# Unblocked patch copies, expert-tile lists worked out on partitions, and a reordered attention loop in an early-fusion transformer layer

### What does this kernel compute?

```python
patches = X.reshape(B, C, 8, 28, 8, 28).transpose(0, 2, 4, 1, 3, 5).reshape(B, 64, 2352)
tokens = concat([class_token, einsum('bpi,hi->bph', patches, W) + b]) * pos_embed
# tree: per text a queue of (parent, left/right); x_t = concat(lr_onehot, X[parent][:-2]), times p**arange(128)
h = concat([tokens, tree(x_txt)], axis=1)                  # 64 x 142 x 128
x = layernorm(h)
xh = einsum('bsi,hoi->bhso', x, Wl) + bl;  Q, K, V = xh @ Wq, xh @ Wk, xh @ Wv
A = softmax(where(causal, -inf, Q @ K.T))                  # no scaling
h = h + concat_heads(A @ V) @ Wo.T + bo
x = layernorm(h)
top_v, top_i = top_k(softmax(x @ gate_w.T), 4);  top_v = softmax(top_v)
routed = sum_e combine[:, e] * (gelu(x @ w1[e] + b1[e]) @ w2[e] + b2[e])
out = h + routed + mean_j shared_mlp_j(x)
```

### What does the change do?

Start: the second pixel tile is zeroed by ScalarE, not GpSimd; the tree's loads are issued from ScalarE's queue; VectorE's patch copies come ahead of its wait for them, and the counters that free the patch buffers are raised at VectorE's start. Attention: TensorE turns the first two sets of main probabilities ahead of the tail's; VectorE takes the tail's reciprocal after the first set of the next maxima, and the tail's copies after two main copies; several waits go. Front: in the first group the slots come ahead of the next group's norm scales; the tile lists are worked out with tiles on partitions (3 columns), turned by TensorE, and copied into one row.

```diff
             pool.wait_ge(pool_const, POOL_CONST)
-            nc.gpsimd.memset(x_tile[1], 0.0).then_inc(zero_rows, 1)
-            pool.wait_ge(zero_rows, 3)
             nc.gpsimd.memset(b2_rows[:, :], 0.0).then_inc(b2_zero, 1)
...
         b2_zero = sem("b2_zero")
+        def setup_act(act):
+            act.wait_ge(zero_rows, 1)
+            nc.scalar.copy(x_tile[1], w_over[0:CHANNELS * STRIP, 0:1].to_broadcast([CHANNELS * STRIP, XT])).then_inc(zero_other, 1)
+        zero_other = sem("zero_other")
...
         TREE_ROW = 21
-        def tree_sp(sp):
-            sp.wait_ge(tree_row, TREE_ROW)
-            sp.dma_start(tree_dram.rearrange("k b t -> b k t"), tree_rows_b).then_inc(tree_out, 16)
-            sp.wait_ge(tree_out, 16)
+        def tree_loads(act):
+            act.wait_ge(tree_row, TREE_ROW)
+            nc.scalar.dma_start(tree_dram.rearrange("k b t -> b k t"), tree_rows_b).then_inc(tree_out, 16)
+            act.wait_ge(tree_out, 16)
             for k in range(2):
                 src = tree_dram[k:k + 1, :, :].rearrange("k b t -> k (b t)").to_broadcast([TEXT, IMAGES * TEXT])
-                sp.dma_start(xT[0:TEXT, 0:IMAGES * TEXT].bitcast(BF16)[:, k * IMAGES * TEXT:(k + 1) * IMAGES * TEXT],
+                nc.scalar.dma_start(xT[0:TEXT, 0:IMAGES * TEXT].bitcast(BF16)[:, k * IMAGES * TEXT:(k + 1) * IMAGES * TEXT],
                              src).then_inc(tree_in, 16)
...
             nc.vector.tensor_copy(lr_cols, tree_cols[:, 2:4, :].rearrange("p k b -> p b k")).then_inc(tree_col, 1)
             dve.wait_ge(tree_col, 2)
-            dve.wait_ge(tree_in, 32)
-            dve.wait_ge(setup_ev, SETUP_EV)
-            patch_dve(dve)
             for p in (0, 2):
                 spread_x(nc.vector, dve, 0, p)
+            dve.wait_ge(tree_in, 32)
...
         def tree_act(act):
+            tree_loads(act)
             spread_x(nc.scalar, act, 0, 1)
...
         def patch_first_sp(sp, u):
-            sp.wait_ge(zero_rows, u + 2)
+            if u == 0:
+                sp.wait_ge(zero_rows, 2)
+            else:
+                sp.wait_ge(zero_other, 1)
             load_x(sp, u, u * CHUNK_IMAGES)
...
         def patch_dve(dve):
-            dve.sem_inc(piece_mm, RING)
-            dve.sem_inc(patch_ev[0], 1)
-            dve.sem_inc(patch_ev[1], 1)
+            dve.wait_ge(setup_ev, SETUP_EV)
             nc.vector.tensor_copy(hT_img[:, :, 0:1].rearrange("p b s -> p (b s)"),
...
                 def t_fill(r):
-                    pe.wait_ge(norm_done, at(i, u, HEADS, OWN * r + OWN))
-                    settle(pe)
-                    pe.wait_ge(max_done, at(i, u, HEADS, HEADS + OWN * r + OWN))
                     for j in range(OWN):
...
                     pe.wait_ge(cat_ev, at(i, u, 2, 0))
                     o_fill(pe)
+                pe.wait_ge(norm_done, at(i, u, HEADS, HEADS))
+                settle(pe)
+                pe.wait_ge(max_done, at(i, u, HEADS, HEADS + 2 * OWN))
+                t_fill(0)
+                t_fill(1)
                 pe.wait_ge(normt_done, at(i, u, 4, 4))
                 tt_fill(pe)
-                t_fill(0)
-                t_fill(1)
                 pe.wait_ge(qk_ev, at(i, u, 3, 6 + 1))
                 qk_fill(pe, u, 2)
+                pe.wait_ge(max_done, at(i, u, HEADS, HEADS + HEADS))
                 t_fill(2)
                 pe.wait_ge(qk_ev, at(i, u, 3, 6 + 2))
                 v_fill(pe, w)
-                pe.wait_ge(resid, at(i, u, 1, 1))
-                pe.wait_ge(tt_ev, at(i, u, 1, 1))
                 pe.wait_ge(tb_ev, at(i, u, 1, 1))
-                pe.wait_ge(vo_ready, at(i, u, 1, 1))
-                settle(pe)
                 f_tail_fill()
...
                 w = 1 - u
                 if not head:
+                    pool.wait_ge(rinvt_done, at(i, u, 1, 1))
+                    settle(pool)
+                    norm_tail()
                     pool.wait_ge(st_mm, at(i, u, 2, 2))
...
                 settle(pool)
                 norm(w, SETS - 1)
-                pool.wait_ge(rinvt_done, at(i, u, 1, 2))
-                settle(pool)
-                norm_tail()
             image(-1, 1, True)
...
                     nc.vector.tensor_copy(probsT[:, r, :, 0:MAIN], bank[r][:, :].rearrange("p (j s) -> p j s", j=OWN)).then_inc(t_ev, 1)
                 mask_maxes(0)
+                if not head:
+                    dve.wait_ge(expt_done, at(i, u, 4, 4))
+                    tail_inverse()
                 mask_maxes(1)
...
                         here = hT[:, bass.ds(i * (2 * SEQ) + (u - 1) * SEQ, SEQ)]
                         nc.vector.scalar_tensor_tensor(here, bank[4][:, 0:SEQ], out_b[:, :], here, ALU.add, ALU.add).then_inc(resid, 1)
-                    dve.wait_ge(tt_mm, at(i, u, 1, 1))
-                    nc.vector.tensor_copy(probsT[:, :, :, MAIN:SEQ],
-                                          bank[5][:, :].rearrange("p (r j s) -> p r j s", r=SETS, j=OWN)[:, :, :, 0:TAIL]).then_inc(tt_ev, 1)
-                    dve.wait_ge(normt_done, at(i, u, 4, 4))
-                    nc.vector.transpose(probsT_t[:, :, MAIN:MAIN + BLOCK], probs_t[:, :, MAIN:MAIN + BLOCK]).then_inc(tb_ev, 1)
                     t_evac(0)
...
                 if not head:
                     t_evac(1)
+                    dve.wait_ge(tt_mm, at(i, u, 1, 1))
+                    nc.vector.tensor_copy(probsT[:, :, :, MAIN:SEQ],
+                                          bank[5][:, :].rearrange("p (r j s) -> p r j s", r=SETS, j=OWN)[:, :, :, 0:TAIL]).then_inc(tt_ev, 1)
+                    dve.wait_ge(tt_ev, at(i, u, 1, 1))
+                    nc.vector.transpose(probsT_t[:, :, MAIN:MAIN + BLOCK], probs_t[:, :, MAIN:MAIN + BLOCK]).then_inc(tb_ev, 1)
                 inverse(1)
...
                     dve.wait_ge(st_mm, at(i, u, 2, 2 + p + 1))
                     tail_maxes(p)
-                dve.wait_ge(expt_done, at(i, u, 4, 4 + 4))
-                tail_inverse()
             image(-1, 1, True, False)
...
         SENDS = 3
         send_to = [carve(GT * TOPK).bitcast(U32).rearrange("p (t k) -> p t k", k=TOPK) for _ in range(SENDS)]
-        tile_iota, listed_f, first_f, beyond = (carve(LISTED) for _ in range(4))
+        LC = -(-LISTED // 128)
+        tile_iota = carve(LC)
+        beyond = carve(LC * EXPERTS).rearrange("p (c e) -> p c e", e=EXPERTS)
+        list_col = carve(2 * LC).rearrange("p (k c) -> p k c", c=LC)
+        first_add = carve(LC)
         tiles_f, last_tile, jump, n_rows = (carve(EXPERTS) for _ in range(4))
...
         gate_mm, gate_x, gate_e, chosen_ready, rank_mm, slots_ready, lists_ready = (sem(n) for n in (
             "gate_mm", "gate_x", "gate_e", "chosen_ready", "rank_mm", "slots_ready", "lists_ready"))
+        list_cols, list_mm = sem("list_cols"), sem("list_mm")
         sh_mm, sh_act, sh_out, sh_add = (sem(n) for n in ("sh_mm", "sh_act", "sh_out", "sh_add"))
...
             nc.gpsimd.iota(next_slot, pattern=[[EXPERT_ROWS, EXPERTS]], base=0, channel_multiplier=0,
                            allow_small_or_imprecise_dtypes=True).then_inc(tables_ready, 1)
-            nc.gpsimd.iota(tile_iota, pattern=[[1, LISTED]], base=0, channel_multiplier=0,
+            nc.gpsimd.iota(tile_iota, pattern=[[128, LC]], base=0, channel_multiplier=1,
                            allow_small_or_imprecise_dtypes=True).then_inc(tables_ready, 1)
...
                                                 start=(e == 0 and k == 0), stop=(e == SHARED - 1 and k == FB - 1))
                     last.then_inc(sh_out, 1)
+            def list_turn():
+                pe.wait_ge(list_cols, 2)
+                for k in range(2):
+                    for c in range(LC):
+                        last = nc.tensor.transpose(bank[6 + k][0:1, c * 128:(c + 1) * 128], list_col[:, k, c:c + 1], ident[:, :])
+                last.then_inc(list_mm, 1)
             turn(0)
...
                 if more:
                     gate(g + 1)
+                else:
+                    list_turn()
                 hidden(g, 1, 1)
...
                 nc.vector.scalar_tensor_tensor(here, bank[4][:, 0:PASS], 1.0 / SHARED, here, ALU.mult, ALU.add).then_inc(sh_add, 1)
-            def lists():
+            def list_columns():
+                by_expert = [128, LC, EXPERTS]
                 link(nc.vector.tensor_tensor(n_rows, next_slot, first_slot, ALU.subtract))
...
                 link(nc.vector.tensor_tensor_scan(last_tile, tiles_f, tiles_f, 0.0, ALU.add, ALU.max))
                 link(nc.vector.tensor_scalar(jump, tiles_f, -128.0, float(EXPERT_ROWS), ALU.mult, ALU.add))
-                link(nc.vector.memset(listed_f, float(SHARED)))
-                link(nc.vector.tensor_scalar(first_f, tile_iota, 128.0, None, ALU.mult))
-                for e in range(EXPERTS):
-                    link(nc.vector.tensor_scalar(beyond, tile_iota, last_tile[:, e:e + 1], None, ALU.is_ge))
-                    if e < EXPERTS - 1:
```

(29 more changed lines are left out.)

### Where does the old version spend its time?

The page is one execution under the profiler, slowest core; times in us unless marked ns, Lnnn a source line. Parts: engine busy times, 40 slices in busy tenths (PEclk is TensorE's granted clock), DMA queues, the critical chain, the costliest instruction groups (busy, mean ns, idle before and its releaser), DMA issues.

```text
span 2246.9 us, 68790 instructions
## 1 busy us (share of the span) xinstructions
PE 1958.8 (87%) x19308; PEld 1683.4 (75%) x19308; DVE 1419.1 (63%) x6273; ACT 1348.3 (60%) x4718; POOL 1444.6 (64%) x2225
## 2 busy tenths in 40 slices
PE   3898987999999999999978787875899999999985
PEld 3777776676777676767656666664899999999984
DVE  6777436767777777777765445456566666666655
ACT  1445326878787787878755555563455555555541
POOL 6777536676767676777747667676455655656654
PEclk7999989999999999999989899898999999999999
DMA  7999599950000000000011111111222222222248
GB/s 162 175 172 183 140 423 419 421 190 0 0 0 0 0 0 0 0 0 0 0 49 52 46 48 52 46 51 46 56 67 69 67 68 67 68 67 69 67 149 308
DMA packets 159489, 213.40 MB, mean 95 GB/s; under 512 B 28400, under 2 KB 128556, under 8 KB 149804
## 3 DMA queue, kind: packets, MB, share of 16 engines
q1 hardware_dynamic: 140486, 174.08, 26.3%
q0 software_dynamic: 18944, 38.60, 5.3%
HBM read 91.62 MB, written 120.98 MB: 95 GB/s over the span
## 4 chain that ended last, share of the span: by engine, by line
PE 49%; DVE 27%; issue 12%; ACT 5%; DMA 3%; POOL 2%; DVEq 2%; SPq 0%; POOLq 0%; ACTq 0%
PE bank L1571 12%; PE bank L1590 11%; PE bank L576 6%; DVE work L1077 5%; PE bank L1301 4%; ACT work L1005 3%; DVE region L1091 3%; DVE region L1077 3%; PE bank L1311 3%; PE bank L800 2%; PE bank L877 2%; DMA xT<-routed_rows 2%; PE bank L859 2%; ACT xT L1343 2%; PE bank L1567 1%
## 5 line engine op out<-in xcount | busy, mean ns | idle before, releaser
L1650 POOL DMA_INDIRECT routed_rows<-xT x300 | 347.8, 1159 | 256.9 <-DVE xT L1637 165.2
L1600 ACT ACTIVATE xT<-bank,xT 128x128 f32<-128x128 f32 x1200 | 342.0, 368 | 269.3 <-PE bank L1571 268.5
L1517 POOL DMA_INDIRECT slot_rows<-xT,work x284 | 277.2, 976 | 134.6 <-issue 81.3
L1613 DVE COPY xT<-region 128x1028 f32 x302 | 214.1, 709 | 212.9 <-issue 199.7
L1571 PE MATMUL bank<-xT 128*128 128x128 f32 x2408 | 331.6, 281 | 2.3 <-DVE xT L1620 2.3
L1590 PE MATMUL bank<-xT 128*128 128x128 f32 x2400 | 317.0, 275 | 0.0
L1571 PEld LDWEIGHTS bank<-xT 128*128 128x128 f32 x2408 | 291.7, 191 | 12.0 <-DVE xT L1620 2.5
L1590 PEld LDWEIGHTS bank<-xT 128*128 128x128 f32 x2400 | 292.1, 192 | 0.0
L954 POOL TENSOR_SCALAR region<-region,work 128x128 f32<-128x128 f32 x512 | 179.2, 372 | 127.3 <-DVE work L1083 127.3
L954 POOL TENSOR_SCALAR work<-work 128x128 f32<-128x128 f32 x528 | 184.8, 372 | 116.2 <-DVE work L1083 116.2
L1016 ACT ACTIVATE work<-work 128x128 f32<-128x128 f32 x528 | 204.4, 389 | 15.5 <-DVE work L1077 14.1
(11 more groups left out here) (259 smaller groups left out, 4243.4 us busy)
## 6 DMA issues: line engine op xcount, KB each, us to landing
slot_rows<-region SPq DMA_DIRECT2D x73, 1040.0 KB, 23.5
region<-in_x_dram SPq DMA_DIRECT2D x192, 196.0 KB
xT<-slot_rows SPq DMA_DIRECT2D x302, 65.0 KB
xT<-routed_rows SPq DMA_DIRECT2D x17, 1024.0 KB, 7.7
region<-in_L_ffn_re_w_dram SPq DMA_DIRECT2D x32, 256.0 KB, 5.6
routed_rows<-xT POOLq DMA_INDIRECT x300
slot_rows<-xT,work POOLq DMA_INDIRECT x284, 2.3
out_dram<-xT SPq DMA_DIRECT2D x17, 256.0 KB, 5.2
```

The lines of the kernel that those rows point to most:

```text
L1517: nc.gpsimd.indirect_dma_start(slot_rows, bass.IndirectOffsetOnAxis(ap=send_to[q][:, j, k:k + 1], axis=0), send[q][:, j, k, :], None).then ...
L1600: nc.scalar.activation(act_r[u % 2][:, k, :], bank[2 + u % 2][:, k * 128:(k + 1) * 128], ACT.Gelu, bias=tile_w[u % 3][:, 2 * HIDDEN + k:2 ...
L1613: nc.vector.tensor_copy(tile_w[c % 3].unsqueeze(1), expert_w[:, bass.ds(e, 1), :]).then_inc(w_ready, 1)
L1650: nc.gpsimd.indirect_dma_start(routed_rows, bass.IndirectOffsetOnAxis(ap=y_to[u], axis=0), y_row[u], None).then_inc(y_sent[u], 16)
```

### How long did it take before?

| what | value |
|---|---|
| median of 3 runs | 2250.02 us |
| profiled execution: its time / its span | 2248.7 us / 2246.9 us |
| TensorE, VectorE, ScalarE, GpSimd busy | 87%, 63%, 60%, 64% of the span |
| mean granted TensorE clock | 0.959 of full |
| attention, two images at 1109.01 and 1133.88 us (same step, `st_fill`) | 24.87 us for the two |
| last group of the front: first and last of the list operations | 1551.6 us, 1574.2 us (starts) |
| last GpSimd send to slots (L1517) | starts 1565.8 us, lands 2.3 us after its issue (median) |
| first weights copy of the routed stage (L1613) | 1583.10 us |
| slots of a group, five VectorE operations (L1454 to L1460), mean | 0.22, 0.17, 0.43, 0.42, 0.17 us |

### What was expected?

Each stage was taken to have its own limit, so the terms were added stage by stage: 8 + 16 + 11 - 3 = 32 us, giving 2218 us. Range 2184 to 2238 us.

### Faster or slower?

The kernel now needs 1.6% less time.

The changed kernel takes 2217.82 us (median of 4 runs, 2212.43 to 2221.06) against 2251.20 us: a ratio of 0.984, 95% interval 0.9812 to 0.9868. The profiled executions, with spans of 2246.9 us before and 2210.6 us after, differ by 36.3 us.

| stage, ending with | before, us | after, us | difference |
|---|---|---|---|
| patches and tree: start of the last patch result's copy | 262.0 | 256.3 | -5.7 |
| weight folding, layer norm, first scores: first tail scores (`st_fill`) | 81.3 | 90.3 | +9.0 |
| attention: last residual | 808.9 | 782.6 | -26.3 |
| front: last gate weights | 393.4 | 393.4 | 0.0 |
| end of the front: first routed product | 38.4 | 24.9 | -13.5 |

A forecast was written before the change was run, and what follows sets the result against it.

The forecast's parts named there:

- Attention, mechanism: In attention, maxima before the tail's reciprocal bring VectorE's later work forward 0.85 us; the late tail transpose loses most of it.
- Attention, size: In attention, a net gain of 0.25 us per image, 16 us for 64 images.
- The lists: At the front's end, a dozen small operations replace 47; the last send becomes the limit, routed stage some 11 us earlier.
- First group: In the front's first group, the slots (1.4 us and a wait for TensorE) delay the next scales: 3 us lost.
- The start: At the start, patch copies run while the tree loads, so the first turn begins 7 to 8 us earlier; 8 counted.

### Why was the prediction right, and which of its terms were not?

The time was forecast as 2218 us, from four terms: 8 us from the start, 16 from attention, 11 from the lists, and 3 lost in the first group of the front. The kernel went from 2251.20 to 2217.82 us. The main cause is attention's new order: with that order alone put back, the kernel takes 2243.08 us, a ratio of 0.9959 to the kernel before against 0.984 for the whole change, some 27 us. The second cause is the lists: with the old lists put back, it takes 2232.47 us, 0.990, some 13.5 us. That the total was hit is partly luck. Attention and the lists brought some 13 us more than forecast, the start some 4 us less, and in the two profiled executions the layer norm ahead of attention took 9.0 us more, with 51.2 us at TensorE's lower clock for 23.9 us, for which no term stood.

- **Attention, mechanism: right.** The prediction said that VectorE's wait of 1.31 us ahead of the tail's reciprocal would be filled with maxima, worth 0.85 us per image, and that the late tail transpose would then make TensorE's tail product the limit and take most of that back. The changed trace shows the product waiting 1.49 us for that transpose, and no idle time behind it. With the reciprocal moved alone, TensorE's and VectorE's tail steps where they were, and all else changed, the kernel takes 2192.22 us, 0.9714 of the kernel before. A steady image takes 12.43 us before, 11.53 us in that kernel and 12.14 us with the whole change: 0.9 us won, 0.6 us of it given back. Over the stage these are 808.9, 751.6 and 782.6 us. The run does not tell TensorE's new order from VectorE's late transpose, since both go back in it.
- **Attention, size: 16 us forecast, 26.3 us measured in the stage.** Per steady image 0.25 us was forecast and 0.29 us measured, but that nearness is luck. The term had been read from one image of 12.22 us, and images of that kind gained only 0.08 us. The other image of each loop turn took 12.63 us: there VectorE stood a further 0.48 us after the reciprocal, in a wait that the profile only calls issue. After the change both take 12.14 us, since VectorE waits 0.74 us for the scores at that point in either image, and the 0.48 us no longer count. The steady images give 18 us. The other 6 to 8 us come once, on entering the loop: TensorE with its old order stood 5.31 us inside the scores' product, and its clock fell to the lower level there (two images in a row 18.9 us apart, at 368.99 and 387.91 us). Both other kernels with TensorE's old order show the same hole (5.31 and 5.58 us, 18.8 and 18.9 us); in the four kernels with the new order it is gone, and TensorE stands 1.75 to 2.02 us ahead of an output product instead. What it waits for, no row shows. In the three other kernels with this attention the stage took 785.4 to 785.7 us, so some 3 of the 26.3 us are this execution's own.
- **The lists: right, 11 us forecast and 13.5 us measured.** 47 operations of 0.39 to 0.54 us became operations of 0.16 to 0.25 us on 3 columns and 2 of about 0.46 us on a row. The last send, at 1540.80 us with 2.33 us to landing, took over as the limit, as forecast. The 2.5 us more are within the spread of that stretch: 24.9 us in the changed kernel, 25.1 to 27.8 us in four others with the new lists, 38.4 us in both with the old.
- **First group: right, 3 us forecast.** From the last residual to the second group's gate weights it costs 4.3 us (36.9 us with the old order, 41.2 us with the new). Putting the slots first makes the scales start 2.9 us later after the last residual (21.0 for 18.1 us). TensorE then idles longer (5.36 for 2.02 us) and runs the next hidden product at the lower clock (granted 0.50 from 1157.0 to 1160.4 us): 2.62 us for 8 matmuls against 1.73 us. Over the whole front 3.3 us are left, when kernels with as much time at the lower clock are compared (old and new order: 393.4 and 396.7 us, 387.2 and 390.5 us). Kernel before and changed kernel both took 393.4 us for the front, which hides this: 65.5 us of it were at the lower clock before, 58.0 us after. Sends that start earlier bring no visible gain; GpSimd's sends wait for slots 18 times, 52.7 us in all (17 times, 31.9 us before).
- **The start: the step that failed.** The prediction counted the copies' 6.76 us and more as won, and took the tree's load as unchanged at 12.49 us. But once the second pixel tile no longer queues behind the tree, both run together: the load takes 17.29 us, and the tree's write ahead of it 8.36 us for 2.81 us. That is 10.35 us lost, more than the copies gave. The first turn begins 3.9 us earlier all the same (42.9 us for 46.8 us), because of a gain that the prediction put at nothing: with the zeroing gone from GpSimd, one small VectorE operation takes 0.26 us for 6.14 us, and the tree's write starts 5.79 us earlier. The patches end about 4 us earlier (mean of 257.2 us in the five kernels with the changed start, 261.0 us in the two with the old). On the time this gain can't be told from nothing: with the old start put back the ratio is 0.9864 (0.9831 to 0.9897), with the new one 0.984 (0.9812 to 0.9868). The Trainium skill, DMA: Bandwidth & Descriptors, section "Queues, rings and completion order", says that SyncE and ScalarE each have a queue row of their own on the same 16 DMA engines, and that an engine takes turns between its rows by packets. The 17.29 us agree with that; moving the load to ScalarE's queue gave it no engines of its own.

### What carries over to other kernels?

When a wait is filled, follow the chain one step further to what its late results release: with the tail's steps set back, a transpose behind two copies became another engine's limit, and each image lost 0.6 us of the 0.9 us that it had won. Read a loop's period over all its turns and at its entry, not from one image: here the two images of one turn differed by 0.4 us, and the entry alone was worth 6 to 8 us. When work moves from one engine to another, look at what ran beside it, not only behind it: the zeroing that left GpSimd freed VectorE for 5.9 us. An operation repeated over a long row on every partition may be worth turning: the same lists with tiles on partitions took a dozen operations of about 0.2 us.

### What did the runs show of the hardware?

- A small VectorE operation (1x63) took 6.14 us while GpSimd zeroed 96x7168 elements beside it (6.09 us, starting 0.01 us later), and 0.26 us with that zeroing on ScalarE. Both kernels with GpSimd's zeroing show it (6.13 and 6.14 us), the five without it 0.25 to 0.72 us.
- Code that is the same up to there began attention at 339.6 to 349.8 us in five profiled executions. In the layer norm the granted clock was 0.50 (the lower of TensorE's two levels, 1.2 GHz) from 270 to 285 us in four of them and 0.89 in the fifth. A stage's gain of 5 us can be hidden or doubled by that, so it is to be read at its own marks, or against a kernel with as much time at the lower clock.
- A small transfer suffers too when another queue streams: the tree's write of 19.2 KB took 8.36 us beside the pixel loads, with the DMA engines busy throughout, and 2.81 us without them, with the engines busy 7% of that time.
